# Low halves of gathered edge tiles subtracted in pieces of 256 columns on VectorE

## The chip, the core and the metric

One core of a Trainium2 chip runs the whole kernel as one launch. The metric is the device time of one execution in microseconds; the median of three executions is given. A second table row comes from one more execution that was profiled.

In what follows PE is TensorE, DVE is VectorE, ACT is ScalarE, POOL is GpSimd and SP is SyncE.

## What is computed

A graph layer is applied twice to 6250 nodes of 512 features with 100,000 edges sorted by destination, and then a mixture of eight experts, two of them for each node.

```
def _sage_layer(h, src, dst, W_self, W_neigh, b, n_nodes):
    agg = jax.ops.segment_sum(h[src], dst, num_segments=n_nodes)
    deg = jax.ops.segment_sum(jnp.ones_like(dst, dtype=h.dtype), dst, num_segments=n_nodes)
    h_neigh = agg / jnp.maximum(deg, 1.0)[:, None]
    return jax.nn.relu(h @ W_self + h_neigh @ W_neigh + b)
...
x = x + gnn(layernorm(x), src, dst, ...)     # two _sage_layer calls
x = x + ffn(layernorm(x)[None], ...)[0]      # 8 experts, top 2, 512 -> 512 -> 512
```

## The kernel before, in words

The work runs in three stages after a layer norm of the input: graph layer 1 (about 80 to 1158 us of the span), graph layer 2 (to about 2232 us) and the experts (to the end).

**Edges.** The sorted edges are cut into 782 tiles of 128. For each tile POOL issues one indirect DMA (line 688), which reads a column of 128 source numbers, `srcT[:, t:t + 1]`, and fetches 128 rows of 512 float32 from DRAM into one of 28 slots of `rows` (part of `store_all`). POOL's program in a layer is nothing but these 782 issues, one after the other. Ahead of every fourth it waits for the semaphore `slot`: SP raises it by 4 (function `freed`, line 582 is its wait and increment) once the tiles that held four slots have been summed. SP also waits for each landing and raises `arr` (function `arrived`, line 572), which tells ACT that tile t is there.

**Nodes.** There are 49 node tiles of 128 nodes. For node tile g every engine steps through a window of ST = 17 edge tiles (k = 0 to 16), and further ones if the window doesn't hold all. Five of the 17 (`WHOLE`) go to PE as plain float32 (line 1646). The other 12 are split in a high and a low half: ACT copies the slot to `r_hi` in the rounded type (`half`, line 834), DVE subtracts it from the slot and writes `r_lo` (`other_half`, line 1227), and PE adds both products with a 0/1 matrix `sel` into PSUM (lines 1655 and 1656; line 1654 is the count of edges, in layer 1 alone). DVE also builds `sel` for three tiles at a time from a number row in PSUM and `dstT` in SBUF (line 1215). `r_hi`, `r_lo` and `sel` are rings of RING = 6.

**Order.** Each engine's order is written out by hand: `layer` calls `step(k, ...)` for each k and, between the steps, the hooks of that k. For DVE the hooks are the low halves of the two dense products (lines 1244 and 1250), the iota (1196) and, in layer 2, the residual, the second layer norm and the routing in small pieces. PE's hooks are the transposes and the dense products (line 1620) with the weights, also in high and low halves.

**Experts' weights.** In layer 1, for 32 of the node tiles (`early`), one block of the experts' weights is split as well: ACT loads two matrices' 128 rows to `raw_blocks` (two slots of `store_all` behind the 28), copies them to `w_hi` (`expert_hi`, line 908), DVE subtracts (`expert_lo`, line 1257, 128 x 1024 elements at once), and ACT stores both halves to DRAM. The lines that matter are

```
dve.tensor_tensor(r_lo[:, ring(k), :], slot_of(t), r_hi[:, ring(k), :].bitcast(F32),
                  ALU.subtract).then_inc(S["lo"] if k < ST else S["lox"], 1)
...
dve.tensor_tensor(w_lo, raw_blocks, w_hi.bitcast(F32), ALU.subtract).then_inc(s_wl, 1)
...
if t >= SLOTS and t % BATCH == 0:
    pool.wait_ge(S["slot"], t - SLOTS + BATCH)
...
pool.indirect_dma_start(
    rows[:, t % SLOTS, :], None, rows_d,
    bass.IndirectOffsetOnAxis(ap=srcT[:, t:t + 1], axis=0)).then_inc(s_rows[t % FLY], 16)
```

Of the kernel before, what the change touches and what calls it, by code (L numbers as in the profile page):

```python
# [27 lines left out]
F32 = mybir.dt.float32  # L28
# [3 lines left out]
ALU = mybir.AluOpType  # L32
# [4 lines left out]
N, D, E = 6250, 512, 100000  # L37
# [7 lines left out]
ST = 17  # L45
# [43 lines left out]
def build(nc, x, src, dst, w_self1, w_neigh1, b1, w_self2, w_neigh2, b2, Wg, W1, eb1, W2, eb2, gamma, beta, out):  # L89
# [6 lines left out]
    with ExitStack() as ctx:  # L96
        def sem(name):
            return ctx.enter_context(nc.semaphore(name))

        def sbc(c, name, shape, dt=F32):  # L100
            return c.enter_context(nc.sbuf_tensor(name, shape, dt))
# [46 lines left out]
        raw_blocks = store_all[:, SLOTS:SLOTS + 2]  # L148
# [57 lines left out]
        with ExitStack() as c2:  # L206
            r_hi = sbc(c2, "r_hi", [P, RING, D], F32R)
            r_lo = sbc(c2, "r_lo", [P, RING, D], F32R)
# [9 lines left out]
            w_hi, w_lo = w_both[:, 0], w_both[:, 1]  # L218
# [111 lines left out]
        s_wl = sem("s_wl")  # L330
# [150 lines left out]
        def ring(k):  # L481

            return k % RING if k < ST else RING - 1

        def split_no(k):

            return k - len([w for w in WHOLE if w < k])

        def free_at(g, k):


            if k == ST:
                return g * ST + (ST // RING * RING + RING)
            if k >= RING:
                return g * ST + (k + 1)
            return g * ST + (RING + min(k - (ST % RING - 1), 0))

        def slot_of(t):

            return rows[:, bass.ds(t % SLOTS, 1), :].rearrange("p a d -> p (a d)")  # L500
# [508 lines left out]
        def _(dve):  # L1009
# [162 lines left out]
            for l in range(2):  # L1172
                S = L[l]
# [16 lines left out]
                def of_tile(g):  # L1190
                    return iota_g[:, g % 2, :] if isinstance(g, int) else \
                        iota_g[:, bass.ds(g % 2, 1), :].rearrange("p a j -> p (a j)")
# [12 lines left out]
                def other_half(k, g, x, t):  # L1205
                    if k % SELW == 0 or k == ST:
                        if k == 0:
                            dve.wait_ge(S["iota"], g + 1)
                        w = min(SELW, ST - k) if k < ST else 1
                        a = ring(k)  # L1210

                        dve.wait_ge(S["seg"], free_at(g, k + w - 1 if k < ST else ST))
                        if k == ST:
                            dve.wait_ge(S["segx"], x + 1)
                        built = dve.tensor_tensor(  # L1215
                            sel[:, a:a + w, :], of_tile(g).unsqueeze(1).to_broadcast([P, w, P]),
                            dstT[:, bass.ds(t, w)].unsqueeze(2).to_broadcast([P, w, P]), ALU.is_equal)
                        if k < ST:
                            built.then_inc(S["sel"], 1)

                    if k in WHOLE:
                        return
                    if k < ST:
                        dve.wait_ge(S["hi"], g * NSPLIT + (split_no(k) + 1))
                    else:
                        dve.wait_ge(S["hix"], x + 1)
                    dve.tensor_tensor(r_lo[:, ring(k), :], slot_of(t), r_hi[:, ring(k), :].bitcast(F32),  # L1227
                                      ALU.subtract).then_inc(S["lo"] if k < ST else S["lox"], 1)

                def loop_end(x1):  # L1230
                    alone(dve, S["segx"], x1 + 1)
# [22 lines left out]
                def expert_lo(b):  # L1254

                    dve.wait_ge(s_wh, b + 1)
                    dve.tensor_tensor(w_lo, raw_blocks, w_hi.bitcast(F32), ALU.subtract).then_inc(s_wl, 1)

                def residual(n):
                    dve.wait_ge(S["dense"], n + 1)  # L1260
# [148 lines left out]
                else:  # L1409
# [11 lines left out]
                    hooks[10] = [(one_hot(1), 3)]  # L1421
                tile_iota(0)
                layer(dve, other_half, hooks, tab_tile, loop_end=loop_end,
                      early={12: [expert_lo]} if l == 0 else None, lead=l)

# [406 lines left out]
```

## Time and profile before

| | |
|---|---|
| median of 3 runs | 3001.88 us (2997.26 to 3003.76) |
| the profiled execution's own time | 2995.49 us |
| its span | 2993.4 us |
| mean granted clock of PE in it | 0.962 |
| busy: PE, DVE, ACT, POOL | 89%, 68%, 49%, 70% of the span |

The span runs from the first to the last instruction of the trace; the execution's time holds some 2 us more around it. Times in the rows below are microseconds from the start of the span, means of a group are nanoseconds. A row of a group says: line, engine, operation, written tile <- read tiles, count | busy time, mean of one | idle time of the engine just ahead of these, and what ended it. In a timeline row equal neighbours are merged ("x2"), and the length is that of both.

### The profile page before, as it was taken

What the parts mean: (1) busy time and instruction counts of PE and PEld (TensorE: products, weight loads), DVE (VectorE), ACT (ScalarE), POOL (GpSimd) and SP (SyncE); (2) the same over time, 40 slices, a digit from 0 to 9 for tenths busy, and PEclk for the clock granted to TensorE, in tenths of its full rate; (3) what the DMA queues carried; (4) which work ended last, traced back from release to release, by engine and by line L of the source; (5) the groups of instructions that cost most, each with busy time, mean ns of one, the idle gap of its engine ahead of it and who ended that gap; (6) DMA issues with size and microseconds to landing.
All of it is one profiled execution on the core that took longest, in us unless ns stands there. A gap on an engine that the chain in (4) does not pass through costs nothing.

```text
span 2993.4 us, 64589 instructions
## 1 busy us (share of the span) xinstructions
PE 2678.8 (89%) x11698; PEld 1963.8 (66%) x11699; DVE 2025.8 (68%) x4826; ACT 1457.1 (49%) x2703; POOL 2091.2 (70%) x2213
## 2 busy tenths in 40 slices
PE   1599999999999997999999999999977999999996
PEld 0376676666666664666666666666656777777785
DVE  7566566666665654787777777777765666666675
ACT  5354444444444443454444544444534555555554
POOL 0777777777777775777777777777734566666665
PEclk9999999999999998999999999999988999999998
DMA  9788888989887776888778877777764665566544
GB/s 361 229 280 288 292 291 288 297 286 295 294 251 223 224 221 214 244 251 249 239 244 249 245 245 244 243 242 243 242 194 112 157 132 116 131 137 122 104 78 67
DMA packets 239193, 663.25 MB, mean 222 GB/s; under 512 B 47128, under 2 KB 48722, under 8 KB 236072
## 3 DMA queue, kind: packets, MB, share of 16 engines
q0 software_dynamic: 151472, 464.79, 56.0%
q10 hardware_dynamic: 62316, 128.09, 12.1%
q1 hardware_dynamic: 25356, 69.89, 7.1%
q14 instruction: 40, 0.33, 0.0%
q8 instruction: 9, 0.15, 0.0%
HBM read 550.93 MB, written 111.69 MB: 221 GB/s over the span
## 4 chain that ended last, share of the span: by engine, by line
POOL 36%; issue 20%; PE 19%; DMA 18%; DVE 3%; ACT 1%; DVEq 1%; POOLq 1%; SPq 1%; ACTq 0%
POOL store_all L688 33%; PE ps L1620 6%; DMA m_g<-gate_scratch,idx_g 5%; DMA out<-store_all,idx_s 5%; PE ps L1646 4%; PE ps L1655 3%; DMA store_all<-h_scratch,srcT 3%; PE ps L1656 3%; DMA store_all<-xn_scratch,srcT 3%; POOL idx_x L701 2%; DVE r_lo L1227 1%; DMA xn_scratch<-store_all 1%; POOL store_all L717 1%; PE ps L1711 1%; POOL m_g L724 1%
## 5 line engine op out<-in xcount | busy, mean ns | idle before, releaser
L834 ACT ACTIVATE r_hi<-store_all 128x512 fp32r x1190 | 732.5, 628 | 682.0 <-SPq L572 457.1
L688 POOL DMA_INDIRECT store_all<-xn_scratch,srcT x782 | 814.8, 1042 | 314.9 <-issue 230.5
L1227 DVE TENSOR_TENSOR r_lo<-store_all,r_hi 128x512 fp32r<-128x512 f32 x1190 | 809.7, 688 | 295.7 <-ACT r_hi L834 292.1
L688 POOL DMA_INDIRECT store_all<-h_scratch,srcT x782 | 810.3, 1036 | 261.1 <-issue 223.2
L1655 PE MATMUL ps<-r_hi,sel 128*128 128x512 f32 x1190 | 571.2, 480 | 54.5 <-DVE r_lo L1227 54.4
L1646 PE MATMUL ps<-store_all,sel 128*128 x980 | 531.6, 624 | 0.0
L1656 PE MATMUL ps<-r_lo,sel 128*128 128x512 f32 x1190 | 482.3, 405 | 0.0
L1215 DVE TENSOR_TENSOR sel<-ps,dstT 128x384 fp32r (+4 forms) x602 | 315.9, 525 | 192.7 <-PE ps L1646 117.4
L1620 PE MATMUL ps<-wts,sT 128*128 128x512 f32 x1176 | 408.5, 458 | 0.0
L1620 PE MATMUL ps<-wts,aT 128*128 128x512 f32 x1176 | 374.5, 427 | 0.0
L1620 PE MATMUL ps<-wts,m_hT 128*128 x1224 | 318.1, 409 | 21.8 <-DVE m_hT L1500 20.8
L1655 PEld LDWEIGHTS ps<-r_hi,sel 128*128 128x128 f32 x1190 | 232.7, 196 | 157.5 <-DVE r_lo L1227 83.8
L1620 PE MATMUL ps<-wts,m_xT 128*128 x1224 | 311.3, 403 | 4.5 <-DVE m_xT L1436 2.6
L1620 PEld LDWEIGHTS ps<-wts,sT 128*128 128x128 f32 x1176 | 229.1, 202 | 110.1 <-issue 70.6
L1620 PEld LDWEIGHTS ps<-wts,m_hT 128*128 128x128 f32 x1224 | 226.6, 192 | 86.9 <-issue 34.7
L1620 PEld LDWEIGHTS ps<-wts,aT 128*128 128x128 f32 x1176 | 220.9, 188 | 89.1 <-issue 45.9
L1620 PEld LDWEIGHTS ps<-wts,m_xT 128*128 128x128 f32 x1224 | 223.1, 189 | 51.9 <-issue 5.6
L1656 PEld LDWEIGHTS ps<-r_lo,sel 128*128 128x128 f32 x1190 | 235.4, 198 | 24.6 <-issue 10.9
L730 POOL DMA_INDIRECT out<-store_all,idx_s x102 | 171.3, 1679 | 97.8 <-DMA store_all<-xn_scratch,idx_x 42.3
L953 ACT ACTIVATE store_all<-ps,b1T 128x128 f32<-128x128 f32 x408 | 116.7, 369 | 229.7 <-PE ps L1769 227.4
L1654 PE MATMUL ps<-ones_col,sel 128*128 128x2 f32 x595 | 145.8, 245 | 88.7 <-DVE r_lo L1227 88.2
L1654 PEld LDWEIGHTS ps<-ones_col,sel 128*128 128x128 f32 x595 | 115.2, 194 | 165.7 <-DVE r_lo L1227 120.9
(274 smaller groups left out, 3295.8 us busy)
## 6 DMA issues: line engine op xcount, KB each, us to landing
expert_weights_scratch<-w_both ACTq DMA_DIRECT2D x64, 512.0 KB, 5.4
wts<-expert_weights_scratch SPq DMA_DIRECT2D x64, 512.0 KB, 5.0
store_all<-in_L_ffn_W ACTq DMA_DIRECT2D x64, 256.0 KB, 5.0
self_t<-xn_scratch ACTq DMA_DIRECT2D x49, 256.0 KB
self_t<-h_scratch ACTq DMA_DIRECT2D x49, 256.0 KB
store_all<-in_x ACTq DMA_DIRECT2D x49, 256.0 KB
store_all<-xn_scratch,srcT POOLq DMA_INDIRECT x782, 4.8
store_all<-h_scratch,srcT POOLq DMA_INDIRECT x782, 4.1
```

What stands on the lines that cost most here:

```text
L688: pool.indirect_dma_start(rows[:, t % SLOTS, :], None, rows_d, bass.IndirectOffsetOnAxis(ap=srcT[:, t:t + 1], axis=0)).then_inc(s_rows[t % ...
L701: pool.tensor_copy(idx_x[:], column(q)).then_inc(M["idx"], 1)
L730: pool.indirect_dma_start(out, bass.IndirectOffsetOnAxis(ap=idx_s[:, 0:1], axis=0), m_y2[:, half], None, compute_op=ALU.add).then_inc(M["s ...
L834: act.activation(r_hi[:, ring(k), :], slot_of(t), ACT.Copy) \
L953: i = act.activation(m_hr[:, k, :], mhT_p[:, k * P:(k + 1) * P], ACT.Relu, bias=bias)
L1215: built = dve.tensor_tensor(sel[:, a:a + w, :], of_tile(g).unsqueeze(1).to_broadcast([P, w, P]), dstT[:, bass.ds(t, w)].unsqueeze(2).to_br ...
L1227: dve.tensor_tensor(r_lo[:, ring(k), :], slot_of(t), r_hi[:, ring(k), :].bitcast(F32), ALU.subtract).then_inc(S["lo"] if k < ST else S["lo ...
L1620: i = pe.matmul(out_ap, lhs[:, a, k, :], w[:, b, k, :], start=start and k == chunks[0] and (a, b) == (0, 0), stop=stop and k == chunks[-1] ...
L1646: pe.matmul(agg_of(g), sel[:, a, :].bitcast(F32), slot_of(t), start=False, stop=False) \
L1654: pe.matmul(deg_of(g), sel[:, a, :], ones_col[:], start=k == 0, stop=False)
L1655: pe.matmul(agg_of(g), sel[:, a, :], r_hi[:, a, :], start=k == 0, stop=False)
L1656: pe.matmul(agg_of(g), sel[:, a, :], r_lo[:, a, :], start=False, stop=False) \
```

## The change

Both subtractions are cut in pieces of D/2 = 256 columns. The edge tile's (512 columns) becomes two instructions, the experts' block's (two matrices of 512 columns in one instruction) becomes four. Waits stay ahead of the first piece and the semaphore is raised by the last one. Nothing else differs.

```
@@ -1224,8 +1224,10 @@
                         dve.wait_ge(S["hi"], g * NSPLIT + (split_no(k) + 1))
                     else:
                         dve.wait_ge(S["hix"], x + 1)
-                    dve.tensor_tensor(r_lo[:, ring(k), :], slot_of(t), r_hi[:, ring(k), :].bitcast(F32),
-                                      ALU.subtract).then_inc(S["lo"] if k < ST else S["lox"], 1)
+                    for c in (slice(0, D // 2), slice(D // 2, D)):
+                        i = dve.tensor_tensor(r_lo[:, ring(k), c], slot_of(t)[:, c], r_hi[:, ring(k), c].bitcast(F32),
+                                              ALU.subtract)
+                    i.then_inc(S["lo"] if k < ST else S["lox"], 1)
...
@@ -1254,7 +1256,11 @@
                 def expert_lo(b):
 
                     dve.wait_ge(s_wh, b + 1)
-                    dve.tensor_tensor(w_lo, raw_blocks, w_hi.bitcast(F32), ALU.subtract).then_inc(s_wl, 1)
+                    for m in range(2):
+                        for c in (slice(0, D // 2), slice(D // 2, D)):
+                            i = dve.tensor_tensor(w_lo[:, m, c], raw_blocks[:, m, c], w_hi[:, m, c].bitcast(F32),
+                                                  ALU.subtract)
+                    i.then_inc(s_wl, 1)
```

## Rows read from the trace of the kernel before

**Rows 1.** The page: the engines, the chain that ended last by engine.

```profile
PE 2678.8 (89%) x11698; PEld 1963.8 (66%) x11699; DVE 2025.8 (68%) x4826; ACT 1457.1 (49%) x2703; POOL 2091.2 (70%) x2213
...
POOL 36%; issue 20%; PE 19%; DMA 18%; DVE 3%; ACT 1%; DVEq 1%; POOLq 1%; SPq 1%; ACTq 0%
```

**Rows 2.** The costliest groups of the page (columns as told above).

```profile
L688 POOL DMA_INDIRECT store_all<-xn_scratch,srcT x782 | 814.8, 1042 | 314.9 <-issue 230.5
L1227 DVE TENSOR_TENSOR r_lo<-store_all,r_hi 128x512 fp32r<-128x512 f32 x1190 | 809.7, 688 | 295.7 <-ACT r_hi L834 292.1
L688 POOL DMA_INDIRECT store_all<-h_scratch,srcT x782 | 810.3, 1036 | 261.1 <-issue 223.2
```

**Rows 3.** Line 688 alone: durations ns min/median/max, first and last start, idle before.

```profile
L688 POOL DMA_INDIRECT store_all<-xn_scratch,srcT x782: 945/949/2919, 81.5 to 1133.4; - x196
L688 POOL DMA_INDIRECT store_all<-h_scratch,srcT x782: 945/949/1457, 1157.7 to 2205.2; - x196
...
  SPq L582: 21.6, 71
...
DMA to landing us min/median/max: 3.5/4.3/8.8
```

**Rows 4.** The waits from 300 to 1100 us (layer 1).

```profile
DVE r_lo L1227 <- ACT r_hi L834: 175.4, 184, 3.3
ACT r_hi L834 <- SPq L572: 173.7, 144, 3.5
...
PEld ps L1654 <- DVE r_lo L1227: 58.0, 69, 3.6
```

**Rows 5.** The waits from 1250 to 2100 us (layer 2).

```profile
ACT r_hi L834 <- SPq L572: 179.1, 141, 5.7
```

**Rows 6.** Busy time by stretch.

```profile
core 0: us, PE busy (x) PEld busy (x) DVE busy (x) ACT busy (x) POOL busy (x), PEclk, DMA share, GB/s
300.00:1100.00 800.00, 757.41 (x3222) 537.03 (x3220) 493.83 (x894) 378.18 (x627) 617.70 (x599) 0.96 0.85 271
1250.00:2100.00 850.00, 790.06 (x3337) 564.83 (x3338) 657.43 (x1834) 413.10 (x719) 656.55 (x634) 0.97 0.80 245
```

**Rows 7.** The timeline near 843 us (start, length, instruction, idle before).

```profile
842.72 1.28 DVE L1227 TENSOR_TENSOR r_lo<-store_all,r_hi 128x512 fp32r<-128x512 f32 x2
842.88 1.35 POOL L688 DMA_INDIRECT store_all<-xn_scratch,srcT  x1 [0.30 <-issue]
```

**Rows 8.** The timeline near 187 us.

```profile
186.53 0.69 DVE L1227 TENSOR_TENSOR r_lo<-store_all,r_hi 128x512 fp32r<-128x512 f32 x1 [0.48 <-ACT r_hi L834]
...
186.57 1.47 POOL L688 DMA_INDIRECT store_all<-xn_scratch,srcT  x1 [0.30 <-issue]
```

**Rows 9.** The timeline near 638 us.

```profile
638.41 0.76 DVE L1227 TENSOR_TENSOR r_lo<-store_all,r_hi 128x512 fp32r<-128x512 f32 x1 [1.22 <-ACT r_hi L834]
638.45 0.95 POOL L688 DMA_INDIRECT store_all<-xn_scratch,srcT  x1 [0.30 <-issue]
```

**Rows 10.** The timeline near 516 us.

```profile
515.92 1.23 DVE L1257 TENSOR_TENSOR w_both<-store_all,w_both 128x1024 fp32r<-128x1024 f32 x1
516.07 1.89 POOL L688 DMA_INDIRECT store_all<-xn_scratch,srcT  x1 [0.30 <-issue]
```

**Rows 11.** The timeline near 631 us.

```profile
630.63 0.42 DVE L1215 TENSOR_TENSOR sel<-ps,dstT 128x256 fp32r x1
630.76 0.95 POOL L688 DMA_INDIRECT store_all<-xn_scratch,srcT  x1 [0.30 <-SPq L582]
```

**Rows 12.** DVE's groups by shape, 92 to 2232 us.

```profile
L1257 DVE TENSOR_TENSOR w_both<-store_all,w_both 128x1024 fp32r<-128x1024 f32 x32 | 39.3, 1229 | 5.6 <-ACT w_both L908 4.3
...
L1322 DVE TENSOR_TENSOR prod<-mask,run 128x16 f32<-128x16 f32 x48 | 8.2, 170 | 0.0
```

**Rows 13.** DVE's groups from the last gather of layer 1 on.

```profile
L1227 DVE TENSOR_TENSOR r_lo<-store_all,r_hi 128x512 fp32r<-128x512 f32 x8 | 5.4, 689 | 10.4 <-ACT r_hi L834 10.4
```

## Prediction, made before the changed kernel was run

> **What bounds the kernel now.** I read the page first: PE is busy 89% of the span, yet the chain that ended last runs 36% through POOL, 20% through issue time and only 19% through PE [rows 1]. So I looked at POOL's one instruction in the graph layers, the gather of line 688. Its two groups have 782 instructions and 1042 and 1036 ns each [rows 2], and the view of the line says that the median is 949 ns [rows 3]. The reader should see the difference: half of the gathers take exactly 949 or less, and something adds about 90 ns to the mean. Start to start, 781 steps in 1133.4 - 81.5 us are 1347 ns, and in 2205.2 - 1157.7 us 1341 ns, which is the mean length and the 0.30 us of issue after each. No more fits: in 71 places the slot semaphore is what came last, but it never held POOL longer than the usual 0.30 us (21.6 / 71) [rows 3]. POOL therefore issues without a stop for two times 1050 us, and its pace is the layers' pace. The consumers confirm it from the other side: ACT waits for landed tiles (SP's line 572) 173.7 us of 800 in layer 1 and 179.1 us of 850 in layer 2 [rows 4, 5], and DVE waits for ACT behind it.
>
> **What lengthens a gather.** The timeline shows it. At 842.88 POOL starts a gather 0.16 us into a subtraction of line 1227 that takes 0.69, so 0.53 us of it are left; the gather takes 1.35 us, 0.40 over the 0.95 of a free one [rows 7]. At 186.57 it starts 0.04 us behind such a subtraction, 0.65 are left, and it takes 1.47, 0.52 more [rows 8]. Behind the 1024-column subtraction of line 1257 at 516.07, 1.08 us are left and it takes 1.89, 0.94 more [rows 10]. Each time the surplus is what is left of DVE's instruction less 0.13 us. A gather that starts during line 1215, whose first input lies in PSUM, takes 0.95 [rows 11]. And at 638.45, also 0.04 us behind a subtraction, POOL gets in first: 0.95 us, while DVE's instruction takes 0.76 [rows 9]. So a subtraction with both inputs in SBUF shuts a gather out at its start, from some 0.04 us after the subtraction's start to 0.13 us before its end. The window of a 512-column piece is 0.688 - 0.17 = 0.516 us, that of 1024 columns 1.229 - 0.17 = 1.057 us [rows 12].
>
> The check of the size: a gather that starts at a random point of a window W waits W/2, so n windows cost n x W^2/2 over the 1.344 us between starts. Line 1227: 1190 x 0.133 / 1.344 = 118 us. Line 1257: 32 x 0.559 / 1.344 = 13 us. Together 131 us. The trace's surplus is 814.8 + 810.3 - 1564 x 0.949 = 141 us [rows 2, 3]; the other 10 I leave to instructions that the change doesn't touch.
>
> **What the change adds on DVE.** No row shows a 256-column subtraction from SBUF. From 688 and 1229 ns for 512 and 1024 columns a column costs 1.057 ns, so a piece of 256 shows 688 - 271 = 417 ns [rows 2, 12]. The lower end would be the 170 ns of a 16-column one plus 240 columns, 424 ns [rows 12], so both sides agree. Two 512-column ones back to back take 1.28 us [rows 7], so the second starts 0.59 after the first, not 0.69: 0.27 us of that are 256 columns, and the second piece starts 0.59 - 0.27 = 0.33 us after the first. The pair ends after 0.33 + 0.417 = 0.75 us, 0.06 later than now. That is 1190 x 0.06 = 71 us more on DVE, and 32 x 3 x 0.06 = 6 us for the experts' blocks. They lie in DVE's idle time: it is busy 494 us of 800 and 657 of 850 [rows 6], and there it waits for tiles that POOL has not fetched. If that cover is gone, each split tile comes to PE 0.06 us later.
>
> The VectorE: DVE Perf Modes page of the Trainium skill (The TRN2 errata) speaks against the edit: SBUF latency is paid once per instruction, so tiles should have 512 elements or more. The trace agrees that there is such a cost (the 0.06 us above, worked out from rows); whether it reaches the end of the layers is the third rival.
>
> **What it takes from POOL.** A piece's window is 0.417 - 0.17 = 0.245 us. I take it that between two pieces (0.33 - 0.29 = 0.04 us from the one's release to the other's start, and 0.04 more till that one shuts) a waiting gather gets in. The evidence [rows 7]: the next subtraction follows at once (x2, 1.28), and the gather waits only for the first, 0.40 us; had it waited for both, it would have been 0.99. The pace becomes about 1.30 us. Line 1227: 2380 x 0.030 / 1.30 = 55 us, 63 less than now. Line 1257: 128 x 0.030 / 1.30 = 3 us, 10 less. Sum 73 us. Bounds: nothing is saved if windows act as now, and all 131 if a short piece never shuts POOL out; I stay at the quadratic rule because it gave 131 of 141.
>
> **What comes off.** After the last gather of layer 1 DVE still does 8 subtractions [rows 13], and the same holds for layer 2: 16 x 0.06 = 1 us. And the slot semaphore may hold POOL now and then, since it already comes within the last 0.30 us at 71 of the 2 x 189 waits, one ahead of every fourth gather [rows 3]: 2 us. The stages before and behind the layers are untouched. Net gain 70 us.
>
> **Is there another bound close by?** The layers shrink by 73 of 2100 us, 3.5%. PE is busy 757 of 800 us (95%) and 790 of 850 (93%) [rows 6], which leaves 5% and 7%, and these are upper ends, as a matmul's row also holds waiting; its weight loads fill 67%. DMA engines are at 0.85 and 0.80 [rows 6] and would reach 0.88; a gather lands after 4.3 us in the median, three gathers later [rows 3]. PE in layer 1 has the least room.
>
> **Rivals.**
> 1. *A consumer or the DMA engines take part of it.* If PE's 95% is real, layer 1 can shrink by less than its half of the gain wherever PE is behind, and slot waits appear. For it: PE's busy share. Against: ACT waits for tiles a fifth of the time. Price: layer 1 gives 10 of its 37 us, so the gain is 43; worse, 15 to 40.
> 2. *It frees nothing, since POOL's start is not shut out by the inputs of a subtraction but by what it writes or issues,* so cutting moves the same waiting about: 0 us. Against: line 1215 writes SBUF too and costs nothing [rows 11]. The SBUF — State Buffer page of the Trainium skill (Who interferes with whom) says that a VectorE instruction with two SBUF inputs contends with a GpSimd instruction that reads SBUF, but infers that descriptor generation needs the write interface alone and is not held by a tensor_tensor. By that inference the time would stay at 3002. The trace disagrees with it: these gathers wait [rows 8, 10].
> 3. *DVE's longer pair comes onto the path.* If PE, not POOL, set the pace, the 1190 split tiles would each come 0.06 us later and POOL's gain would buy nothing: 71 us slower, 3073. It decides once POOL waits on slots in earnest; today it waits for nothing.
> 4. *The two pieces shut POOL out as one.* If the second piece takes the turn before the waiting gather, the window is 0.33 + 0.245 = 0.575 us and line 1227 costs 1190 x 0.165 / 1.344 = 146 us, 28 more, the experts' blocks (window 1.24) 18, 5 more, and 1 at the ends: 34 us slower, 3036. The point is the 0.04 us between release and start. Against: the same 0.04 us between two instructions let the gather in [rows 7].
>
> **How the numbers follow.** The profiled execution took 2995.5 us, 6.4 under the median of 3001.9 but near the lowest run of 2997.3; I subtract the gain from the median. Forecast (gain 50 to 90 us) 0.76: 3001.9 - 70 = 2932 us. Rival 1 (gain 8 to 50) 0.12. Rival 2 0.05. Rivals 3 and 4 0.07 together. A measurement of this kernel can tell 0.2%, 6 us. So faster by more 0.88, within it 0.05, slower 0.07. The range should leave out 2 in 10: from 2915 (gain 87, windows nearer to nothing) to 2960 (gain 42, rival 1's likely price); what lies above it is the rest of rivals 1 to 4.
>
> **What would show each step.** In the changed profile: line 1227 with 2380 instructions of 417 ns (380 to 440); a pair 0.75 us from first start to last end; gathers with median 949 and mean 995 ns, the largest surplus behind line 1227 about 0.25 us instead of 0.52; first to last start of a layer's gathers near 1015 us instead of 1050; ACT's waits for SP's line 572 shorter, not gone. I am wrong if the mean stays at 1039 (rival 2), rises to 1055 (rival 4), or if POOL's idle time before line 688 grows over 0.30 us each with slot waits (rivals 1, 3).

## The result, and the profile after

The changed kernel takes 2979.91 us in the median (2971.62 to 2986.03, 9 runs), the kernel before 3001.6 us (2993.86 to 3003.76, 10 runs). The ratio is 0.9929, with a 95% interval of 0.9916 to 0.9943: faster by 0.7%, 22 us, where 70 were forecast, and outside the range. The profiled execution took 2973.56 us, 22 less than the one of before.

The page of the changed kernel: busy time, the chain that ended last by engine, and the four groups that answer to [rows 2].

```profile
PE 2676.1 (90%) x11698; PEld 1958.2 (66%) x11699; DVE 2101.6 (71%) x6112; ACT 1439.6 (48%) x2703; POOL 2023.3 (68%) x2213
...
PE 33%; POOL 26%; issue 17%; DMA 17%; DVE 3%; DVEq 1%; ACT 1%; POOLq 1%; SPq 1%; ACTq 0%
...
L1228 DVE TENSOR_TENSOR r_lo<-store_all,r_hi 128x256 fp32r<-128x256 f32 x2380 | 887.4, 419 | 214.0 <-ACT r_hi L834 212.3
L688 POOL DMA_INDIRECT store_all<-xn_scratch,srcT x782 | 791.4, 1012 | 314.7 <-issue 227.6
L834 ACT ACTIVATE r_hi<-store_all 128x512 fp32r x1190 | 722.5, 625 | 522.4 <-SPq L572 254.9
L688 POOL DMA_INDIRECT store_all<-h_scratch,srcT x782 | 771.6, 987 | 282.0 <-issue 217.8
```

Line 1227 has become line 1228: 2380 instructions of 419 ns (417 were forecast). The gathers' surplus is what is above the median of 946 ns: 791.4 + 771.6 - 1564 x 0.946 = 83 us, from 141. So POOL was given 58 of the 73 us. The reader should see the chain: it ran 36% through POOL and 19% through PE [rows 1], and now 26% and 33%.

Line 688 alone in the changed kernel, as in [rows 3], with its wait for slots:

```profile
L688 POOL DMA_INDIRECT store_all<-xn_scratch,srcT x782: 942/946/3104, 81.5 to 1109.9; - x196
L688 POOL DMA_INDIRECT store_all<-h_scratch,srcT x782: 940/946/1846, 1137.8 to 2163.8; - x196
...
  SPq L582: 47.2, 98
```

PE's matmul that closes each node tile, in the changed kernel (count, ns min/median/max, first and last start):

```profile
L1668 PE MATMUL ps<-zero_row,zero x98: 245/266/348, 123.1 to 2197.6; 2*128 2x2 f32 x98
```

The same matmul in the kernel before:

```profile
L1662 PE MATMUL ps<-zero_row,zero x98: 245/266/348, 124.9 to 2220.4; 2*128 2x2 f32 x98
```

From these rows come two lengths that the rest goes by. Layer 1, from its first gather to the first one of layer 2: 1157.7 - 81.5 = 1076 us before, 1137.8 - 81.5 = 1056 us now. Layer 2, from its first gather to its last closing matmul: 2220.4 - 1157.7 = 1063 us before, 2197.6 - 1137.8 = 1060 us now. Layer 1 gave 20 us and layer 2 gave 3. That is 23; the layers carry the whole of the 22 us. Yet POOL began its last gather of layer 2 1026 us after the first, not 1048: it was 22 us ahead and then waited. POOL's wait after that last gather, from the waits of the kernel before:

```profile
POOL idx_x L701 <- DMA xn_scratch<-store_all: 45.4, 1, 45.4
```

And from those of the changed kernel:

```profile
POOL idx_x L701 <- DMA xn_scratch<-store_all: 64.0, 1, 64.0
```

It is 19 us longer now.

And the waits from 1250 to 2100 us show who was late there. The kernel before:

```profile
ACT r_hi L834 <- PE ps L1656: 75.3, 71, 3.5
...
ACT sT L892 <- PE ps L1670: 54.2, 28, 3.7
...
PE ps L1686 <- issue: 32.7, 39, 0.9
...
PE ps L1655 <- DVE r_lo L1227: 26.3, 52, 1.2
...
POOL store_all L688 <- SPq L582: 11.3, 37, 0.3
```

The changed kernel:

```profile
ACT sT L892 <- PE ps L1676: 136.7, 39, 3.7
...
ACT r_hi L834 <- PE ps L1662: 98.0, 89, 2.6
ACT r_hi L834 <- SPq L572: 53.9, 35, 5.8
...
PE ps L1692 <- issue: 33.6, 40, 0.9
...
POOL store_all L688 <- SPq L582: 32.1, 59, 3.2
...
PE ps L1661 <- DVE r_lo L1228: 25.7, 51, 1.3
```

ACT's waits for landed tiles fell from 179.1 [rows 5] to 53.9 us; it now waits for PE (136.7 and 98.0 us, from 54.2 and 75.3), and POOL waits for slots up to 3.2 us at a time, where 0.3 was the longest before. The tiles have landed and the engines behind are not there yet. PE's own waits did not change: some 33 us ahead of the bias product that opens a node tile's dense products (line 1686, now 1692), once a node tile, and 26 us for `r_lo`. Together they are all or nearly all its idle time in this stretch, 59 us of 850 in the changed kernel and 60 in the kernel before. So in the middle of layer 2 PE had next to nothing to gain from earlier tiles, even before the change.

### The profile page after: what moved, and what is told of

Same layout as the page of the kernel before. It is cut to its first block, busy times and chain, and to the rows that moved or that the text cites. A ratio compares the mean times of both kernels' runs of the same rounds, so it can differ in the third digit from the quotient of the medians.

```text
span 2971.8 us, 67065 instructions
## 1 busy us (share of the span) xinstructions
PE 2676.1 (90%) x11698; PEld 1958.2 (66%) x11699; DVE 2101.6 (71%) x6112; ACT 1439.6 (48%) x2703; POOL 2023.3 (68%) x2213
## 4 chain that ended last, share of the span: by engine, by line
PE 33%; POOL 26%; issue 17%; DMA 17%; DVE 3%; DVEq 1%; ACT 1%; POOLq 1%; SPq 1%; ACTq 0%
POOL store_all L688 23%; PE ps L1626 11%; PE ps L1652 6%; DMA m_g<-gate_scratch,idx_g 5%; PE ps L1661 5%; PE ps L1662 4%; DMA out<-store_all,idx_s 4%; DMA store_all<-xn_scratch,srcT 3%; DMA store_all<-xn_scratch,idx_x 2%; POOL idx_x L701 1%; PE ps L1717 1%; DVE r_lo L1228 1%; PE ps L1683 1%; DMA xn_scratch<-store_all 1%; PE ps L1676 1%
## 5 line engine op out<-in xcount | busy, mean ns | idle before, releaser
L1228 DVE TENSOR_TENSOR r_lo<-store_all,r_hi 128x256 fp32r<-128x256 f32 x2380 | 887.4, 419 | 214.0 <-ACT r_hi L834 212.3
L688 POOL DMA_INDIRECT store_all<-xn_scratch,srcT x782 | 791.4, 1012 | 314.7 <-issue 227.6
L834 ACT ACTIVATE r_hi<-store_all 128x512 fp32r x1190 | 722.5, 625 | 522.4 <-SPq L572 254.9
L688 POOL DMA_INDIRECT store_all<-h_scratch,srcT x782 | 771.6, 987 | 282.0 <-issue 217.8
```

The source lines that it names most:

```text
L688: pool.indirect_dma_start(rows[:, t % SLOTS, :], None, rows_d, bass.IndirectOffsetOnAxis(ap=srcT[:, t:t + 1], axis=0)).then_inc(s_rows[t % ...
L834: act.activation(r_hi[:, ring(k), :], slot_of(t), ACT.Copy) \
L1228: i = dve.tensor_tensor(r_lo[:, ring(k), c], slot_of(t)[:, c], r_hi[:, ring(k), c].bitcast(F32), ALU.subtract)
```

## The experiments

Each experiment is given by its edit against the kernel named. The table gives the time, the ratio to the kernel before on the same chip, and the two lengths worked out as above from each profile's first gathers and last closing matmul. "Surplus" is the gathers' time over 946 to 949 ns each.

| run | us | ratio (95%) | layer 1, us | layer 2, us | surplus 1 / 2, us |
|---|---|---|---|---|---|
| before | 3001.6 | | 1076 | 1063 | 73 / 68 |
| the change | 2979.9 | 0.9929 (0.9916 to 0.9943) | 1056 | 1060 | 52 / 32 |
| edge tiles only | 2978.5 | 0.9937 (0.9920 to 0.9953) | 1059 | 1061 | 55 / 32 |
| experts' blocks only | 2989.4 | 0.9980 (0.9968 to 0.9992) | 1062 | 1064 | 61 / 73 |
| cut in layer 1 only | 2977.4 | 0.9944 (0.9928 to 0.9961) | 1055 | 1061 | 50 / 68 |
| cut in layer 2 only | 2993.0 | 0.9988 (0.9977 to 1.0000) | 1071 | 1061 | 68 / 28 |
| no 4th gather, 512 | 2922.2 | 0.9765 (0.9715 to 0.9815) | 1008 | 1050 | |
| no 4th gather, 256 | 2936.8 | 0.9813 (0.9774 to 0.9853) | 1016 | 1059 | |
| pieces of 128 | 3048.6 | 1.0187 (1.0118 to 1.0256) | 1086 | 1097 | 81 / 58 |
| pieces of 128, waits | 3065.5 | 1.0217 (1.0197 to 1.0237) | 1092 | 1113 | 87 / 56 |
| pieces of 256, waits | 2975.9 | 0.9925 (0.9907 to 0.9943) | 1051 | 1061 | 48 / 32 |
| before, DVE padded | 2998.6 | 0.9997 (0.9982 to 1.0013) | 1068 | 1065 | 67 / 71 |
| 4 plain tiles in layer 2 | 2971.9 | 0.9905 (0.9888 to 0.9921) | 1053 | 1061 | 48 / 64 |
| 6 plain tiles in layer 1 | 2973.3 | 0.9906 (0.9889 to 0.9923) | 1047 | 1066 | 41 / 34 |
| 6 in layer 1, 512 in layer 2 | 2975.2 | 0.9916 (0.9895 to 0.9937) | 1045 | 1072 | 40 / 79 |
| 7 in layer 1, 512 in layer 2 | 2994.0 | 0.9979 (0.9962 to 0.9996) | 1056 | 1068 | 35 / 77 |

A profile is one execution, and the same part of the same code differs in it by up to some 5 us, once by 10 (layer 2 with 512 columns: 1061 to 1072). The two kernels without the 4th gather and the two with pieces of 128 were executed twice each, the others four to ten times. Of the two without the 4th gather, the profile of the one with 512 columns is its faster execution (2917.63 us, the other 2926.86), that of the one with 256 its slower one (2939.28, the other 2934.38), so a difference between these profiles is on the large side.

**Which part of the edit, and where.** Edge tiles only (`w_lo` stays one instruction):

```
-                    for m in range(2):
-                        for c in (slice(0, D // 2), slice(D // 2, D)):
...
+                    dve.tensor_tensor(w_lo, raw_blocks, w_hi.bitcast(F32), ALU.subtract).then_inc(s_wl, 1)
```

> Only the edge tiles' subtraction is cut in two, the experts' blocks stay whole. Theory A (POOL waits less, and where the consumers of the gathers now set the pace they take the rest back): 2980 to 2988 us, since line 1257 cost gathers about 10 us in layer 1 and the consumers had room there. Theory B (the pieces' fixed cost on DVE eats the gain): the same total, so this run alone doesn't part them; it says which edit carries the 22 us.

Experts' blocks only (`r_lo` stays one instruction of 512 columns):

> Only the experts' blocks are cut in four, the edge tiles stay at 512 columns. Theory A: POOL's surplus in layer 1 falls from 73 to about 63 us and nothing is added in layer 2: 2992 us. Theory B: at most 6 us of it comes back: 2992 to 2998.

The edge tiles in pieces in one layer alone (the experts' blocks in four in the first of the two, whole in the second):

```
-                    for c in (slice(0, D // 2), slice(D // 2, D)):
+                    for c in (slice(0, D // 2), slice(D // 2, D)) if l == 0 else (slice(0, D),):   # or l == 1
```

> Edge tiles cut in two in layer 1 alone (and the experts' blocks in four), layer 2 with 512 columns. Theory A: layer 1 gives its 20 us and layer 2 gave only 3: 2983 us; layer 2 is 1063 us from its first gather to its last closing matmul, gathers again without a wait on slots. Theory B with a loss in layer 2: faster than the change, below 2978, because the longer pairs go.

> Edge tiles cut in two in layer 2 alone, layer 1 as before. Theory A: layer 2 is at the consumers' own pace whatever POOL saves, so 2997 us, within 5 us of the kernel before, with slot waits of POOL as in the changed kernel. A third theory, that layer 1's earlier end upsets layer 2, would give 2980.

The edge tiles carry it: with them alone the time can't be told from the changed kernel's, and the experts' blocks alone are worth 7 us. Layer 2's cut, alone, is worth 4 us of 2997 and its interval touches 1, though it more than halves the surplus there (68 to 28 us). Without it (cut in layer 1 only) the time is the changed kernel's. The gain of the change is layer 1's.

**How fast are the consumers by themselves?** The gathers of every fourth edge tile are left out: their slots keep old rows, so the sums are of wrong rows, while ACT, DVE and PE do all their work.

```
                 for t in range(TT):
+                    if t % 4 == 3:
+                        continue
...
             def arrived(l, b, j):
+                if j % 4 != 3:
                     sp.wait_ge(s_rows[j % FLY], ...)      # counts without the missing gathers
                 sp.sem_inc(L[l]["arr"], 1)
```

> The kernel before, but every fourth gather isn't issued (its slot keeps old rows; all of ACT's, DVE's and PE's work on it is done), so POOL needs about 586 x 1.34 = 786 us a layer and the consumers alone set the pace. Theory A: layer 2 hardly moves, about 1055 to 1060 us from first gather to last closing matmul against 1063, because the consumers were at their own pace already; layer 1 falls to 1000 to 1030 us. If the consumers had the room that the prediction gave them, both fall by over 70 us, to below 990.

> The changed kernel with the same gathers left out. Against skip_512 only DVE's instruction lengths differ. If the longer pair of pieces is on the consumers' path (theory B), each layer is longer than in skip_512, up to 35 us (588 pairs x 0.06). If PE's own work and waits set the pace (theory A), both layers are within 5 us of skip_512's.

The kernel with 512 columns, where the gather is line 695, with its wait for slots:

```profile
L695 POOL DMA_INDIRECT store_all<-xn_scratch,srcT x587: 940/946/2264, 81.6 to 1044.2; - x196
L695 POOL DMA_INDIRECT store_all<-h_scratch,srcT x587: 940/947/1714, 1090.0 to 2104.6; - x196
...
  SPq L587: 510.9, 345
```

Its closing matmul:

```profile
L1669 PE MATMUL ps<-zero_row,zero x98: 245/256/266, 122.2 to 2139.8; 2*128 2x2 f32 x98
```

POOL now waits 510.9 us for slots, so the consumers set the pace. Layer 2 takes 2139.8 - 1090.0 = 1050 us: 13 us under the kernel before. Layer 1 takes 1090.0 - 81.6 = 1008 us, 68 under it. The same two views of the one with pieces of 256 columns, first the gathers:

```profile
L695 POOL DMA_INDIRECT store_all<-xn_scratch,srcT x587: 940/946/2900, 81.8 to 1052.1; - x196
L695 POOL DMA_INDIRECT store_all<-h_scratch,srcT x587: 940/946/1857, 1097.8 to 2122.9; - x196
...
  SPq L587: 504.4, 300
```

Then the closing matmul:

```profile
L1675 PE MATMUL ps<-zero_row,zero x98: 245/256/266, 125.5 to 2156.6; 2*128 2x2 f32 x98
```

2156.6 - 1097.8 = 1059 us and 1097.8 - 81.8 = 1016 us: 9 and 8 us longer. Layer 2 had 13 us of room at most, not 37, so theory A has the main point. Whether the pieces shrink that room (theory B) is read from PE's busy time over the whole layers, by the same instructions in every run. Kernel before, changed kernel, then without the 4th gather with 512 and with 256 columns; for each, layer 2 and layer 1:

```profile
core 0: us, PE busy (x) PEld busy (x) DVE busy (x) ACT busy (x) POOL busy (x), PEclk, DMA share, GB/s
1157.70:2220.40 1062.70, 976.09 (x4089) 693.43 (x4089) 807.69 (x2222) 507.00 (x881) 810.33 (x782) 0.96 0.80 244
81.50:1157.70 1076.20, 991.19 (x4235) 705.20 (x4235) 657.02 (x1181) 499.11 (x825) 815.05 (x784) 0.96 0.83 263
...
1137.80:2197.60 1059.80, 976.58 (x4089) 690.75 (x4089) 841.87 (x2817) 493.87 (x881) 771.63 (x782) 0.96 0.79 245
81.50:1137.80 1056.30, 988.06 (x4235) 702.79 (x4235) 698.15 (x1872) 495.75 (x825) 791.68 (x784) 0.96 0.84 268
...
1090.00:2139.80 1049.80, 969.26 (x4089) 691.80 (x4089) 801.33 (x2222) 492.16 (x881) 618.14 (x587) 0.96 0.67 199
81.60:1090.00 1008.40, 960.14 (x4235) 696.03 (x4235) 645.86 (x1181) 493.34 (x825) 597.60 (x590) 0.98 0.73 230
...
1097.80:2156.60 1058.80, 977.83 (x4088) 692.88 (x4088) 843.24 (x2817) 492.42 (x881) 600.74 (x587) 0.96 0.65 197
81.80:1097.80 1016.00, 963.99 (x4235) 694.69 (x4235) 691.28 (x1872) 490.66 (x825) 626.16 (x589) 0.98 0.72 229
```

Length less busy time is PE's idle time. In layer 2 it is 86.6 us in the kernel before, 83.2 in the changed one, 80.5 and 81.0 in the two whose consumers run alone. So only 6 us of the 13 are waits of PE that earlier tiles could take away, and the changed kernel got 3 of them, which is what the layer gained. The pieces add 0.4 us of waiting.

The 9 us between 512 and 256 columns lie in PE's busy time (969.26 against 977.83), though its work is the same. What differs there is the granted clock: by the clock records of the traces, PE had the lower of its two levels (1.2 GHz, where 2.4 is the upper) for 74 us of layer 2 with 512 columns and for 87 us with 256, and for 83 and 81 us in the kernel before and the changed one. A matmul of a plain tile shows 592 ns at the upper level and 1057 ns at the lower (medians from 1200 to 2100 us in the kernel before), so a us at the lower level loses about 0.44; for 13 us more of it that is an estimate of 6 of the 9 us. That pieces of 256 columns slow layer 2 is therefore not shown.

In layer 1 PE's idle time is 85.0, 68.2, 48.3 and 52.0 us: here there was room, and the pieces cost PE 4 us of waiting when it sets the pace.

What is in the consumers' pace is seen in the chain of waits, from 1250 to 2100 us, by line. In the kernel before:

```profile
by line: POOL store_all L688 30.7%; issue 13.7%; PE ps L1620 13.4%; PE ps L1646 8.2%; PE ps L1655 7.5%; DMA store_all<-h_scratch,srcT 7.1%; PE ps L1656 6.3%; DVE r_lo L1227 2.1%; PE ps L1711 1.8%; PE ps L1677 1.2%; PE ps L1702 1.0%; PE ps L
```

In the changed kernel:

```profile
by line: PE ps L1626 27.0%; PE ps L1652 16.5%; PE ps L1661 14.7%; PE ps L1662 12.3%; issue 7.6%; PE ps L1717 3.6%; DVE r_lo L1228 2.6%; PE ps L1683 2.2%; PE ps L1708 2.1%; PE ps L1676 2.0%; PE ps L1692 1.9%; PE ps L1738 1.7%; DVEq L1228 1.0
```

POOL led with 31%; in the changed kernel it is not among the lines, and what leads is PE's matmuls. PE's busy share doesn't tell the two apart: over layer 2 it is 92% in all four kernels, with its weight loads at 65% to 66%. The missing 8% are waits inside a node tile and at the layer's ends.

**More pieces.** Four pieces of 128 columns, and the same with a wait that is long satisfied ahead of each piece but the first; then that wait in the changed kernel:

```
-                    for c in (slice(0, D // 2), slice(D // 2, D)):
+                    for c in [slice(q * D // 4, (q + 1) * D // 4) for q in range(4)]:
+                        if c.start:                                     # second run only
+                            dve.wait_ge(S["hi"] if k < ST else S["hix"], 1)
```

> The changed kernel with four pieces of 128 columns for each edge tile. Gathers wait less again: window 0.28 - 0.17 = 0.11 us, 4760 x 0.006 / 1.27 = 23 us instead of 55 in all. DVE's chain for a tile grows by two more times 0.066 us. Theory B: layer 2 longer by up to 588 x 0.13 = 78 us, total above 3000. Theory A: total within 10 us of the changed kernel, around 2975.

> The kernel with four pieces of 128 columns, with a wait on a semaphore that is long satisfied ahead of every piece but the first. In the run without it, 127 gathers waited past the piece that they met, for 89 of that run's 139 us of surplus. Theory C (pieces that stand behind each other with no wait between them often keep the port): with the waits the gathers get in and the surplus falls to 40 to 60 us. Rival (they keep it whatever stands between): surplus stays near 139 us. Theory B (DVE's time for a tile is on the consumers' path) expects the total still over 3000 us.

> The changed kernel with such a wait between its two pieces. Theory C: layer 1's surplus falls from 51 to about 40 us, the 21 gathers that waited past their piece go, and the total gains up to 10 us of layer 1: 2968 to 2976. If the wait costs DVE time instead (theory B): 2980 to 2990.

The gathers with four pieces, from the page:

```profile
L688 POOL DMA_INDIRECT store_all<-xn_scratch,srcT x782 | 820.7, 1049 | 315.1 <-issue 228.5
L688 POOL DMA_INDIRECT store_all<-h_scratch,srcT x782 | 798.5, 1021 | 290.5 <-issue 224.0
```

820.7 + 798.5 - 1564 x 0.947 = 138 us of surplus, where 23 for line 1228 and some 15 for the rest were expected: as much as with one piece. The windows did shrink, but gathers waited through several of them. Going through every gather of the trace that starts during such a piece, 127 last more than 0.06 us longer than the rest of that piece allows, for 89 us together; in the changed kernel there are 21, for 13 us, 11 of them in layer 1, and in the kernel before none (the counts move by a few with how the margin is taken). One of the 21, in the changed kernel:

```profile
734.43 1.42 DVE L1228 TENSOR_TENSOR r_lo<-store_all,r_hi 128x256 fp32r<-128x256 f32 x4
...
734.92 1.75 POOL L688 DMA_INDIRECT store_all<-xn_scratch,srcT  x1 [0.30 <-issue]
```

The four pieces, of two tiles, stand 0.33 us apart, the last ends at 735.85. The gather starts 0.15 into the second and takes 1.75 us, 0.80 over 0.95: the end of the fourth less 0.13. This is the fourth rival's mechanism, in some places. Theory C doesn't hold: a satisfied wait between the pieces changes little or nothing (surplus 142 against 138 us with four, 80 against 83 with two; 115 such gathers of 127 and 16 of 21 are left). What decides whether POOL or the next piece is served was not found. In these runs it befell chains of pieces more than pairs, but that is a reading and not a test. Layer 2 of the first of these runs, by stretch as above:

```profile
1168.30:2265.60 1097.30, 1002.77 (x4088) 698.79 (x4088) 915.13 (x4007) 497.19 (x881) 798.54 (x782) 0.94 0.77 237
```

It takes 37 us more than the changed kernel's, and three things differ at once: POOL has 26 us more surplus, PE is idle for 94.5 us against 83.2, and PE's lower clock lasts 122 us against 81, which by the estimate above is 18 us. The total above 3000 us is what theory B expected, but this run doesn't part DVE's longer work from the other two.

**Is DVE's time paid at once?** The kernel before, with a small instruction more ahead of each subtraction, that reads one column of PSUM:

```
+                    dve.tensor_scalar(pad_s[:, k:k + 1], of_tile(g)[:, 0:1], 1.0, None, ALU.max)
                     dve.tensor_tensor(r_lo[:, ring(k), :], ...
```

> The kernel before with one small DVE instruction more ahead of each edge tile's subtraction: it reads one column of PSUM, so it takes DVE's time (at least the 0.06 us of a second piece, up to its 0.15 us) and leaves the port alone. If DVE's longer work for a tile is paid as soon as it is there, the total rises by 30 to 70 us, to 3030 to 3070. If it is paid only where the consumers set the pace, and POOL does in both layers of the kernel before: layer 1 stays at 1076 +- 5 us; layer 2, where the consumers alone need 1050 of 1063 us, at 1063 to 1080; total 3000 to 3018.

The added instruction (count, ns min/median/max):

```profile
L1228 DVE TENSOR_SCALAR pad_s<-ps x1190: 134/149/232, 106.6 to 2212.6; 128x1 f32 x183, 128x1 f32<-128x1 f32 x16
```

DVE's instructions overlap, so its shown 149 ns are not what it adds. One pair of the two:

```profile
1502.50 0.14 DVE L1228 TENSOR_SCALAR pad_s<-ps 128x1 f32 x1
1502.56 0.68 DVE L1229 TENSOR_TENSOR r_lo<-store_all,r_hi 128x512 fp32r<-128x512 f32 x1
```

The subtraction starts 0.06 us after it, and from the small one's start to the subtraction's end are 0.75 us in the median: as much as a pair of 256-column pieces takes, and 0.06 over the single one. This is the change's cost on DVE without its gain on POOL, some 71 us over both layers, and it changes nothing: 2998.6 us, ratio 0.9997 (0.9982 to 1.0013). At POOL's old pace DVE's longer work for a tile costs nothing, as the prediction had it.

**Does less work for PE help layer 2?** `WHOLE` is made a pair, one for each layer (and `NSPLIT` with it):

```
-WHOLE = (2, 5, 8, 11, 14)
+WHOLE = ((2, 5, 8, 11, 14), (2, 6, 10, 14))                 # 4 plain tiles in layer 2
+WHOLE = ((1, 4, 7, 10, 13, 16), (2, 5, 8, 11, 14))          # 6 plain tiles in layer 1
```

> The changed kernel, but in layer 2 only 4 of a window's 17 tiles go to PE as plain float32 (k = 2, 6, 10, 14) and 13 are split. PE's chain in layer 2 has 2 x 0.43 us for a plain tile and 2 x 0.23 for a split one, so 0.40 us less a node, 49 x 0.40 = 20 us; DVE gets 49 x 0.75 = 37 us more. If PE's own work sets layer 2's pace: layer 2 near 1040 to 1045 us instead of 1060, total 2958 to 2965. If DVE sets it: layer 2 up to 1095, total up to 3015.

Line 688 in layer 2, and its wait for slots in the whole run:

```profile
L688 POOL DMA_INDIRECT store_all<-h_scratch,srcT x782: 942/947/1932, 1134.7 to 2176.0; - x196
...
  SPq L582: 24.1, 79
```

The slot waits are back at a level like that of before (24.1 us in 79, 0.3 each), so PE's and DVE's pace is no longer what holds POOL. But layer 2 still takes 1061 us, since the surplus there rose to 64 us: POOL sets the pace again. Why it doubled, for 49 subtractions more, was not found.

```profile
1134.70:2195.30 1060.60, 971.58 (x4088) 695.82 (x4088) 862.65 (x2915) 529.10 (x930) 804.20 (x782) 0.95 0.80 245
```

PE's busy time fell by 5 us, where 20 were expected; its lower clock lasted 102 us here against 81, which by the estimate above hides 9 of them. Two limits lie within a few us of each other. The total, 0.9905 (0.9888 to 0.9921), cannot be told from the changed kernel's.

**Work moved from DVE to PE in layer 1,** where PE has room:

> The changed kernel, but in layer 1 six of the 17 tiles go to PE as plain float32 (k = 1, 4, 7, 10, 13, 16) and 11 are split: 49 subtractions fewer, of which each costs gathers about 47 / 595 = 0.08 us, so 4 us less surplus, and 0.06 to 0.75 us less of DVE in each node. PE gets 49 x 0.6 us more. If POOL sets layer 1's pace and PE has room there (1016 against 1056 us): layer 1 about 1052, total 2975. If PE has no room: layer 1 up to 1085, total 3010.

> Layer 1 with six plain tiles and pieces of 256 columns, layer 2 as in the kernel before (512 columns, five plain tiles), the experts' blocks in four. Layer 1 as in the run with six plain tiles, 1047 to 1052 us, layer 2 1061 to 1064: total 2965 to 2975, faster than the changed kernel by 5 to 12 us.

> The same with seven plain tiles in layer 1 (k = 1, 3, 5, 8, 11, 13, 15) and ten split. POOL's surplus in layer 1 falls by 4 to 8 us more; PE gets 0.6 us more a node, 29 us more in all, on a consumers' pace of 1016 + 29 us with six. If PE has the room, layer 1 is 1040 to 1045; if it is at its bound, 1060 to 1080. I expect the second by a little: total 2975 to 2990.

With six plain tiles layer 1 takes 1047 and 1045 us, 10 less than the changed kernel, and the surplus falls to 41 and 40 us. The intervals of the totals, 0.9906 and 0.9916, overlap the changed kernel's: no version was shown to beat it. The second stayed at 2975.2 us, just above the 2965 to 2975 expected, since its layer 2 took 1072 us and not 1061 to 1064. With seven, layer 1 is back at 1056 us though its surplus is the lowest (35 us), and PE is idle for 51 us of it, as when the consumers run alone: PE is the bound there.

## Why the prediction was wrong

- **POOL issues without a stop and sets the pace of both layers:** right for layer 1, and half right for layer 2. A padded DVE costs nothing in either. But from 1250 to 2100 us PE's waits were 60 us before and 59 after POOL became faster, so in layer 2 PE was as much the bound as POOL. The chain of layer 2 leads through POOL for 31%, and that alone doesn't say what a faster POOL is worth.
- **A subtraction from two SBUF tensors shuts a gather out, from 0.04 us after its start to 0.13 us before its end:** the widths bore it out (419 ns, surplus halved in layer 2 from 68 to 32 us). The SBUF — State Buffer page of the Trainium skill (Who interferes with whom) infers that a tensor_tensor doesn't hold descriptor generation, since that needs the write interface; in these traces such a gather issue waits, and cutting the tensor_tensor shortens the wait.
- **The sum of 73 us on POOL:** 58 came. Line 1228 kept 72 us of surplus over both layers where 55 were forecast. 13 us of that are the gathers that waited past their piece, 11 of them in layer 1, by the mechanism of rival 4, which I had put at all or nothing; rows 7 to 10 showed no chain of pieces. The other 4 us were not looked into; that gathers and subtractions don't meet at random, as the rule W/2 assumes, would do it and was not tested. The rule itself held in the kernel before, where line 1227 cost gathers 122 us (118 by the rule) and line 1257 14 (13). The prediction's windows of 0.516 and 1.057 us should read 0.518 and 1.059, which moves the sum by 1 us.
- **"Is there another bound close by?" is the step that failed.** I took from [rows 6] that PE had 5% and 7% left, "and these are upper ends" of its busy share, so that 3.5% would pass, and named layer 1 as the tighter one. Run by themselves the consumers need 1008 us of 1076 in layer 1 and 1050 of 1063 in layer 2: 6% and at most 1.2% of room. Layer 2 was the tight one. Its idle PE is waits inside each node tile, for `r_lo` and ahead of the bias product, that no faster gather takes away: 86.6 us before, and still 80.5 when tiles are always there. That is rival 1, a consumer taking part of the gain, in the other layer than the one I named; the 22 us lie in its worse case, 15 to 40. Layer 1's room came out near the 5% that I read there, by the same reading of the busy share that failed in layer 2, so that one is luck.
- **What the busy share can't show:** the page Perfetto Trace Analysis of the Trainium skill (Identifying the Most-Contended Engine) would judge PE's headroom by MFU, the matmuls' useful work as a share of the peak, and by weight-load time, rather than by matmul busy time. Here the weight-load share of layer 2 was 65% before and 65% after, and 66% and 65% where the consumers ran alone, so it doesn't tell these apart either, and the measurement with fewer gathers decides.
- **DVE's longer pair lies in idle time:** the padded kernel bears it out at POOL's old pace. With POOL out of the way the pair adds 4 us to PE's waits in layer 1, where POOL still set the pace of the changed kernel, and 0.4 in layer 2. Of the 9 us between the two profiles of layer 2 some 6 are, by the estimate above, a difference in the granted clock, so rival 3 was not shown to take anything with two pieces. The rule of the VectorE: DVE Perf Modes page of the Trainium skill (The TRN2 errata), that many small tiles pay the latency each time, agrees with the 0.75 us of a pair against 0.69 on DVE; no run shows it at the end of a layer.
- **The sum again, with what was measured:** layer 1 21 us less surplus, 20 gained; layer 2 36 us less surplus, of which PE was waiting for some 6 and got 3, and 3 gained. 23, and the median fell by 22. The step that failed is worth some 33 us of the 48 between forecast and measurement, and the surplus that stayed on POOL 15.

## What to carry to other kernels

Where one engine issues without a stop, its pace looks like the bound, but what its speed-up is worth is set by the next one's own pace, and busy shares don't tell that: over layer 2 PE was busy 92% before, after, and with its tiles always there. Two views do tell. Leave out a part of the bound engine's work and see how far the stage shrinks, here 68 us in one layer and 13 in the other. And ask of the next engine's idle time which waits it is made of, and whether the bound engine is behind them. When two such profiles differ by a few us, compare idle and busy time and the granted clock before naming a cause. And a lock that is cut in shorter pieces gives way only if the waiting side gets in between them; here two pieces helped and four gave the whole wait back.

## What the runs showed of the hardware

- A gather issued by POOL takes 0.94 to 0.95 us when DVE isn't in the way. If it starts between 0.04 us after the start and 0.13 us before the end of a DVE subtraction with both inputs in SBUF, it takes longer by what is left of the subtraction less 0.13 us [rows 7, 8, 10]; if it starts within the first 0.04 us, DVE's instruction grows by 0.06 us instead (0.76 against 0.69) [rows 9]. DVE's line 1215, with one input in PSUM, doesn't hold it: of the 173 gathers of the kernel before that start during it none is over 0.01 us longer.
- Subtractions of 128, 256, 512 and 1024 columns show 285, 419, 688 and 1229 ns.
- Back to back they overlap: pieces of 256 columns start 0.33 us apart, and a small instruction ahead of a 512-column one adds 0.06 us.
- Between back-to-back pieces the gather isn't always let in (0.80 us of surplus where each piece takes 0.42), and a satisfied wait between them doesn't help. Why was left open.
- A matmul of PE on a plain 512-column tile shows 592 ns at the upper of its two clock levels (2.4 GHz) and 1057 ns at the lower (1.2 GHz). Layer 2 spent from 74 us (no 4th gather, 512) to 148 us (pieces of 128, waits) at the lower one.
